# A grouped 3x3 convolution as minimal filtering along rows, on a Trainium2 core

### What does this kernel compute?

```python
y = jnp.einsum('bchw,kc->bkhw', x, w1) + b1[None, :, None, None]      # 256 -> 128 channels
y = jax.nn.relu(_bn_nchw(y, g1, be1))
y = lax.conv_general_dilated(y, w2, window_strides=(1, 1), padding=[(1, 1), (1, 1)],
        feature_group_count=P, ...)                                   # 3x3, 32 groups of 4 channels
y = y + b2[None, :, None, None]
y = jax.nn.relu(_bn_nchw(y, g2, be2))                                 # statistics over all pixels
y = jnp.einsum('bphxy,pch->bpcxy', y.reshape(B, P, H_DIM, Hh, Ww), w3) + b3[None, :, :, None, None]
y = jax.nn.relu(_bn_paths(y, g3, be3))
x = _bn_nchw(jnp.sum(y, axis=1) + x, g4, be4)                         # then layer 1: attention
```

### What does the change do?

A unit is now a pair of images by 8 output rows (14 units instead of 28 chunks), and each pair of output rows is made from four combinations of its four input rows: row 0 less row 2, row 1 plus row 2, row 2 less row 1, row 1 less row 3. GpSimd forms these from a padded FP32 image into which ACT rectifies directly; ACT rounds them to the high part and DVE subtracts for the low part. The three rows of the weights become four, so there are 12 taps in place of 9, but each combination has 3 taps of 3 products and covers 4 row pairs of two images (448 columns): 36 products for a unit of 896 outputs. A unit fills four PSUM banks. ACT copies the first with the bias added, and DVE combines it with the other three into the even and odd rows and takes two statistics. Differences and banks have two slots.

```diff
-            pool.memset(y1_hi[:, :, :, :].bitcast(F32), 0.0).then_inc(pad_zeroed, 1)
-            pool.memset(y1_lo[:, :, :, :].bitcast(F32), 0.0).then_inc(pad_zeroed, 1)
+            pool.memset(y1_p[:, :, :, :], 0.0).then_inc(pad_zeroed, 1)
+
+            for u in range(UNITS):
+                j, pair = u // 2, slice(u % 2 * 2, u % 2 * 2 + 2)
+                d, r = d_f[u % 2], j * ROWS
+                pool.wait_ge(y1_act, 2 * min(j + 2, NCH) - 1 + u % 2)
+                if u >= 2:
+                    pool.wait_ge(y1_split, u - 1)
+                pool.tensor_tensor(d[:, :, 0:ROWS], y1_p[:, pair, r:r + ROWS],
+                                   y1_p[:, pair, r + 2:r + 2 + ROWS], ALU.subtract)\
+                    .then_inc(d_made, 1)
+                odd, even = (y1_p[:, pair, r + k:r + k + ROWS - 1:2] for k in (1, 2))
+                pool.tensor_tensor(d[:, :, ROWS:ROWS + 4], odd, even, ALU.add).then_inc(d_made, 1)
+                pool.tensor_tensor(d[:, :, ROWS + 4:DROWS], even, odd, ALU.subtract)\
+                    .then_inc(d_made, 1)
...
-            with act.Fori(0, NCH) as j:
-                for b in range(BATCH):
-                    act.wait_ge(conv2_done, j * BATCH + b + 1)
-                    A(chunk_of(b, j), ps[:, b, 0:CHUNK], ACT.Identity, bias=c1("b2"))\
-                        .then_inc(y2_stored, 1)
...
+            def relu_one(j, q):
+
+                pair = slice(2 * q, 2 * q + 2)
+                A(y1_p[:, pair, j * ROWS + 1:(j + 1) * ROWS + 1, 1:1 + IMG],
+                  y_raw[:, pair, j * CHUNK:(j + 1) * CHUNK].rearrange("p b (r c) -> p b r c", c=IMG),
+                  ACT.Relu, bias=c1("bias1"), scale=c1("scale1")).then_inc(y1_act, 1)
+
+            for j in range(2):
+                for q in range(2):
+                    relu_one(j, q)
+            for u in range(UNITS + 1):
+                if u < UNITS:
+                    act.wait_ge(d_made, 3 * (u + 1))
+                    if u >= 2:
+                        act.wait_ge(conv2_done, DIFFS * (u - 1))
+                        act.wait_ge(y1_split, u - 1)
+                    A(d_hi[u % 2][:, :, :, :], d_f[u % 2][:, :, :, :], ACT.Copy).then_inc(y1_hi_done, 1)
+                    if u // 2 + 2 < NCH:
+                        relu_one(u // 2 + 2, u % 2)
+                if u:
+                    act.wait_ge(conv2_done, DIFFS * (u - 1) + 1)
+                    if u >= 3:
+                        act.wait_ge(m_read, DIFFS * (u - 2))
+                    A(m_one[(u - 1) % 2][:, :, :, :],
+                      ps[:, DIFFS * ((u - 1) % 2), 0:CHUNK].rearrange("p (b r c) -> p b r c", b=2, c=IMG),
+                      ACT.Identity, bias=c1("b2")).then_inc(m_copied, 1)
...
+            for u in range(UNITS + 1):
+                if u < UNITS:
+                    dve.wait_ge(y1_hi_done, u + 1)
+                    if u >= 2:
+                        dve.wait_ge(conv2_done, DIFFS * (u - 1))
+                    dve.tensor_tensor(d_lo[u % 2][:, :, :, :], d_f[u % 2][:, :, :, :],
+                                      d_hi[u % 2][:, :, :, :].bitcast(F32), ALU.subtract)\
+                        .then_inc(y1_split, 1)
+                if u:
+                    v, j, at = u - 1, (u - 1) // 2, (u - 1) % 2
+                    one, both, diff = (t[at][:, :, :, :] for t in (m_one, m_sum, m_diff))
...
+                    dve.wait_ge(m_copied, v + 1)
+                    dve.wait_ge(conv2_done, DIFFS * v + 2)
+                    dve.tensor_tensor(both, m[1], one, ALU.add).then_inc(m_read, 1)
+                    dve.tensor_tensor(diff, one, m[1], ALU.subtract).then_inc(m_read, 1)
+                    dve.wait_ge(conv2_done, DIFFS * v + 3)
+                    dve.wait_ge(m_read, DIFFS * v + 1)
+                    dve.tensor_tensor(rows[:, :, :, 0], m[2], both, ALU.add).then_inc(m_read, 1)
+                    dve.wait_ge(conv2_done, DIFFS * v + 4)
+                    dve.wait_ge(m_read, DIFFS * v + 2)
+                    dve.tensor_tensor(rows[:, :, :, 1], m[3], diff, ALU.add).then_inc(m_read, 1)
+                    dve.wait_ge(m_read, DIFFS * v + 4)
+                    for b in (2 * at, 2 * at + 1):
+                        dve.bn_stats(stats_at(0, j * BATCH + b), chunk_of(b, j)).then_inc(y2_stats, 1)
...
-            def conv2(j, b, rows_ready):
-                pe.wait_ge(y1_split, BATCH + rows_ready)
-                pe.wait_ge(y2_stored, j * BATCH + b + 1)
-                pairs = []
-                for t in range(TAPS):
...
+            for u in range(UNITS):
+                pe.wait_ge(y1_split, u + 1)
+                if u >= 2:
+                    pe.wait_ge(m_read, DIFFS * (u - 1))
+                for k in range(DIFFS):
+                    pairs = []
+                    for dx in range(3):
+                        t = 3 * k + dx
+                        hi, lo = (differences(s[u % 2], k)[:, :, :, dx:dx + IMG] for s in (d_hi, d_lo))
+                        pairs += [(taps_hi[:, t], hi), (taps_hi[:, t], lo), (taps_lo[:, t], hi)]
+                    out = ps[:, DIFFS * (u % 2) + k, 0:CHUNK].rearrange("p (b r c) -> p b r c", b=2, c=IMG)
+                    products(out, pairs).then_inc(conv2_done, 1)
```

More of the change, by code:

```diff
@@ L30 @@
 PADW = IMG + 2
-TAPS = 9
+DIFFS = 4
+TAPS = 3 * DIFFS
+DROWS = 2 * ROWS
+UNITS = 2 * NCH
 EPS = 1e-5
@@ L181, in conv_attention_kernel @@
     pad_at = [cursor[0], cursor[0] + BATCH * PADW * PADW * 4]
-    y1_hi = place("y1_hi", [PART, BATCH, PADW, PADW], F32R)
-    y1_lo = place("y1_lo", [PART, BATCH, PADW, PADW], F32R)
+    y1_p = place("y1_p", [PART, BATCH, PADW, PADW])
+    cursor[0] += BATCH * PADW * PADW * 4
+    dwide = 2 * DROWS * PADW * 4
+    d_f, d_hi, d_lo = ([place(f"d_{t}{i}", [PART, 2, DROWS, PADW], F32 if t == "f" else F32R,
+                              at=pad_at[1] + (2 * q + i) * dwide) for i in range(2)]
+                       for q, t in enumerate(("f", "hi", "lo")))
+    taps_f = place("taps_f", [PART, TAPS, PART], at=pad_at[1] + 6 * dwide)
+    assert 6 * dwide + TAPS * PART * 4 <= BATCH * PADW * PADW * 4
     y2_hi = place("y2_hi", [PART, BATCH, PIX], F32R, at=pad_at[0])
@@ L201, in conv_attention_kernel @@
     x_ring = place("x_ring", [PART, BATCH, HALVES, CHUNK])
-    y1_f = place("y1_f", [PART, BATCH, CHUNK], at=ring_at)
+    m_one, m_sum, m_diff = ([place(f"m_{t}{i}", [PART, 2, 4, IMG], at=ring_at + (2 * q + i) * CHUNK * 4)
+                             for i in range(2)] for q, t in enumerate(("one", "sum", "diff")))
     y2_c = place("y2_c", [PART, BATCH, CHUNK], at=ring_at)
     y2_t = place("y2_t", [QSUB, 2, 4, PART + 1], at=ring_at + BATCH * CHUNK * 4)
-    taps_f = place("taps_f", [PART, TAPS, PART])
+    w2_u = place("w2_u", [PART, HDIM * TAPS])
+    w2_s = place("w2_s", [PART, HDIM * 3])
     taps_hi = place("taps_hi", [PART, TAPS, PART], F32R)
     taps_lo = place("taps_lo", [PART, TAPS, PART], F32R)
-    l0_end = cursor[0]
+    l0_end = max(cursor[0], bufs_at + 12 * HALVES * CHUNK * 4)
     w1_n = place("w1_n", [PART, CIN], at=tmp_at)
-    w2_n = place("w2_n", [PART, HDIM * TAPS], at=tmp_at + 1024)
+    w2_n = place("w2_n", [PART, HDIM * 9], at=tmp_at + 1024)
     w3_n = place("w3_n", [PART, HALVES, PATHS * HDIM], at=tmp_at + 2048)
@@ L333, in conv_attention_kernel @@
     y1_split = sem("y1_split")
+    d_made = sem("d_made")
+    m_copied = sem("m_copied")
+    m_read = sem("m_read")
     conv2_done = sem("conv2_done")
-    y2_stored = sem("y2_stored")
     y2_stats = sem("y2_stats")
@@ L782, in root @@
                 act.wait_ge(var_ready, k + 1)
-            for free, n in ((y1_stored, BATCH), (y2_stored, BATCH), (y2_turned, BATCH),
+            for free, n in ((y1_stored, BATCH), (y2_turned, BATCH),
                             (act_read, N_ACT), (s_stats, 2 * HALVES * SUMS), (s_evac, ONE), (o_evac, ONE)):
@@ L802, in _ @@
             act.wait_ge(bn1_ready, 1)
-            with act.Fori(0, NCH) as j:
-                for b in range(BATCH):
[L805 to L809, removed]
-                    act.wait_ge(conv2_done, j * BATCH + b + 1)
-                    A(chunk_of(b, j), ps[:, b, 0:CHUNK], ACT.Identity, bias=c1("b2"))\
-                        .then_inc(y2_stored, 1)
+            act.wait_ge(pad_zeroed, 1)
+            def relu_one(j, q):
[22 more added lines that the diff above has]
+                      ACT.Identity, bias=c1("b2")).then_inc(m_copied, 1)
             root(1)
@@ L980, in copy @@
                 return dve.tensor_copy(dst, src)
-            for free, n in ((y1_split, BATCH), (y2_t_ready, BATCH), (dve_read, N_DVE - ALONE),
+            for free, n in ((y2_t_ready, BATCH), (dve_read, N_DVE - ALONE),
                             (proj_lo, USLACK), (sub_done, ONE),
@@ L992, in _, with taps_of @@
             dve.wait_ge(weights_loaded, 16 * N_WEIGHTS)
+            def taps_of(t, n):
+                return t[:, :].rearrange("p (i y x) -> p i y x", y=n, x=3)
```

(30 more changed lines are left out.)

### What did one profiled run look like?

How to read it: one execution, slowest core, us unless ns; L and a number is a source line. 1 busy time by engine, 2 the same in 40 slices (tenths; PEclk the granted TensorE clock), 3 DMA queues, 4 the chain that set the end, 5 groups by cost and what they waited for, 6 DMA issues and landing times.

```text
span 2951.1 us, 47079 instructions
## 1 busy us (share of the span) xinstructions
PE 2760.2 (94%) x12823; PEld 2335.4 (79%) x12823; DVE 2229.8 (76%) x3328; ACT 1691.4 (57%) x3102; POOL 1534.6 (52%) x1043
## 2 busy tenths in 40 slices
PE   7998588888888899999999999999999999999997
PEld 3887355665555799999898999889988988899995
DVE  3414799999999577787857877776877786677777
ACT  4313545555555566666656666656666665666665
POOL 3005899999998034445514544442444452344545
PEclk9999698888897999999999999999999999999999
DMA  6000222222222621111231111142111124000100
GB/s 194 0 0 4 60 72 76 72 65 78 75 65 90 210 66 45 44 56 62 88 113 63 53 54 44 56 130 77 63 56 44 44 75 150 14 26 25 37 13 19
DMA packets 127217, 189.90 MB, mean 64 GB/s; under 512 B 23378, under 2 KB 116882, under 8 KB 127122
## 3 DMA queue, kind: packets, MB, share of 16 engines
q1 hardware_dynamic: 127122, 188.75, 20.3%
HBM read 117.99 MB, written 51.38 MB: 57 GB/s over the span
## 4 chain that ended last, share of the span: by engine, by line
PE 75%; issue 11%; DVE 9%; ACT 2%; POOL 1%; DMA 1%; SPq 1%; DVEq 1%; POOLq 0%; ACTq 0%
PE ps L1327 74%; DVE buf L1141 5%; DVE p_lo L1211 1%; POOL buf L726 1%; DVE p_f L1278 1%; ACT path_w L832 1%; DMA xq_lo<-lo_spill 1%; DMA x_ring<-in_x 0%; SPq L463 0%; PE ps L1575 0%; DVEq L1130 0%; PE ps L1416 0%; POOL o_buf L751 0%; ACT p_hi L931 0%; ACT dull L851 0%
## 5 line engine op out<-in xcount | busy, mean ns | idle before, releaser
L763 POOL TENSOR_TENSOR p_sum<-p_f,p_sum 128x448 f32<-128x448 f32 (+1 forms) x644 | 761.4, 1182 | 676.3 <-DVE p_lo L1211 674.1
L1327 PE MATMUL ps<-staged,path_w 98*128 98x448 f32 x1792 | 549.2, 447 | 109.8 <-DVE buf L1141 81.7
L1204 DVE TENSOR_TENSOR row_max<-ps,row_max 128x448 f32<-128x448 f32 (+1 forms) x644 | 398.6, 619 | 316.8 <-ACT scores L904 316.1
L1141 DVE SCALAR_TENSOR_TENSOR buf<-ps,buf 128x896 f32<-128x896 f32 x615 | 620.3, 1080 | 16.4 <-PE ps L1327 13.2
L1327 PEld LDWEIGHTS ps<-staged,path_w 98*128 98x128 f32 x1792 | 368.5, 226 | 290.3 <-DVE buf L1141 232.3
L931 ACT ACTIVATE p_hi<-p_f 128x448 fp32r<-128x448 f32 (+1 forms) x700 | 404.1, 577 | 331.9 <-PE ps L1327 327.5
L1211 DVE TENSOR_TENSOR p_lo<-p_f,p_hi 128x448 fp32r<-128x448 f32 (+1 forms) x700 | 546.9, 782 | 2.7 <-ACT p_hi L931 0.9
L1327 PE MATMUL ps<-p_hi,v_hi 128*128 128x448 f32 (+1 forms) x1400 | 523.8, 374 | 19.1 <-DVE p_lo L1211 18.5
L726 POOL TENSOR_TENSOR buf<-buf,buf 128x896 f32<-128x896 f32 x243 | 513.3, 2112 | 33.6 <-ACT buf L861 14.3
L1327 PE MATMUL ps<-xq_hi,t_hi 128*128 (+3 forms) x1400 | 528.1, 377 | 1.3 <-DVE t_lo L1193 1.3
L1327 PE MATMUL ps<-p_lo,v_hi 128*128 128x448 f32 (+1 forms) x1400 | 513.1, 366 | 0.0
(11 more groups left out here) (180 smaller groups left out, 2779.5 us busy)
## 6 DMA issues: line engine op xcount, KB each, us to landing
xq_hi<-hi_spill SPq DMA_DIRECT2D x43, 448.0 KB, 4.0
xq_lo<-lo_spill SPq DMA_DIRECT2D x43, 448.0 KB, 4.6
x_ring<-in_x SPq DMA_DIRECT2D x28, 448.0 KB, 4.3
staged<-y_hi SPq DMA_DIRECT2D x224, 56.0 KB, 1.9
x_again<-in_x SPq DMA_DIRECT2D x28, 448.0 KB, 3.5
s_spill<-buf SPq DMA_DIRECT2D x28, 448.0 KB, 3.2
x_res<-s_spill SPq DMA_DIRECT2D x28, 448.0 KB, 4.1
out<-o_buf SPq DMA_DIRECT2D x28, 448.0 KB, 2.9
```

The lines of the kernel that those rows point to most:

```text
L763: pool.tensor_tensor(p_sum[0:m, :], p_f[0:m, i % FRING], (p_f[0:m, 0] if i == 1 else p_sum[0:m, :]), ALU.add)\
L1141: dve.scalar_tensor_tensor(acc, ps[:, s:s + 2, 0:CHUNK], 0.0, acc if i or like else x_again[0][:, :, :], ALU.max, ALU.add).then_inc(dve_re ...
L1204: dve.tensor_tensor(row_max[0:m, :], ps[0:m, i % SRING, 0:CHUNK], scores[0:m, 0] if i == 1 else row_max[0:m, :], ALU.max)\
L1327: return nc.tensor.matmul(out, lhsT, rhs, start=start, stop=stop)
```

### What were the times without the change?

| | before |
|---|---|
| time, median of 3 | 2952.13 us |
| profiled execution | 2952.8 us, span 2951.1 us |
| mean granted TensorE clock | 0.955 |
| busy: PE, DVE, ACT, GpSimd (POOL) | 2760.2, 2229.8, 1691.4, 1534.6 us |
| chain that ended last: PE, issue, DVE | 75%, 11%, 9% |

### What happened to the run time?

Run time went down by 1.6%.

The kernel after the change takes 2905.14 us, the median of four runs (2902.91 to 2908.19), beside 2952.93 us before (2950.18 to 2954.68): 47.8 us less, a ratio of 0.9836 with a 95% interval from 0.9824 to 0.9849. The forecast was 2908 us, between 2896 and 2930.

What follows compares the result with a forecast made beforehand. The prediction took TensorE's products to set the convolution's pace, other engines keeping up. It summed 2952.1 - 52.5 + 4.5 + 0.7 + 0.5, about 2905 us, and with some DVE slip 2908 us, between 2896 and 2930.

Steps and rivals of the forecast that it cites:

- The main cause: Convolution on TensorE: 504 products in place of 756, 252 fewer, taking 52.5 us off the path.
- Their price per piece: TensorE in the convolution: each product costs 0.208 us, from 192 products in a busy 40 us stretch.
- The slower start: Before the convolution's first product: a first chain of about 13 to 14 us, 4 to 5 us more than before.
- The end and the setup: Last unit's combination and two statistics add some 0.7 us; three more taps in the setup add 0.5 us.
- DVE near its limit: Convolution units: DVE needs 5.9 to perhaps 7 us of 7.5 us; some slip moves about 2905 to 2908 us.
- The other side: Convolution: GpSimd needs over 11 us per unit, TensorE starves, kernel about 2965 us; chance of slower 0.07.

### Why was the prediction right, and where it was off?

**The main cause.** The convolution's length is the number of products times their distance on TensorE, which is busy without a gap between the first and the last, before the change and after it. 756 products became 504. From the first to the last product the stage went from 160.76 to 109.01 us, 51.75 us less, and the kernel from 2952.9 to 2905.1 us. Leaving 252 products out of the old kernel, with nothing else changed, took it to 2906.0 us (a new wait of TensorE for ACT's copy, 4.25 us, and the lower clock behind it, 1.6 us, kept it from 2900); forming 252 more in the new kernel took it to 2961.0 us, about 4 us more than its trace explains. So the number of products, in either structure, accounts for the difference to within that wait and a few us.

**Their price per piece.** The prediction took it from a stretch of the trace in which TensorE was never idle (192 products in 40 us, 0.208 us), and not from the mean duration of a product, 377 ns, which overlaps with its neighbours; that would have promised 95 us. The distance is 0.2099 us in the old kernel (728 distances from 85.95 to 238.77 us) and 0.2128 us in the new one (359 distances from 112.98 to 189.37 us). So 252 fewer give 52.9 us, and the 504 that are left give back 504 x 0.0029 = 1.5 us. The start gives 0.3 us more: in both kernels TensorE, idle for 9.5 and 12.1 us before, begins at the lower level of its clock, 1.2 GHz: the first 11 to 13 products stand 0.37 us apart, and the granted clock between 80 and 90 us is 0.85 before and 0.77 after the change. That costs 2.3 us in the old kernel and 2.0 us in the new. Together that is 51.7 us, as measured; 52.5 us had been forecast.

**The slower start, mis-sized.** It was put at 4 to 5 us more, from a first chain of 13 to 14 us. The chain from the first activation to the first product takes 11.52 us where it took 8.91: 2.6 us more. Its terms as they were given add up to 11.1 to 13.4 us and not to 13 to 14. The three activations took 3.28 us until GpSimd began, within their 2.7 to 3.6; GpSimd took 4.05 us where 4.4 to 5.8 had been given, the rounding 1.75 us in place of 1.9, and the subtraction 2.23 us in place of 2.1.

**The end and the setup, mis-sized.** The last unit's combination and statistics were put at 0.7 us more; the last product stood 4.60 us ahead of the next stage and now 4.82, 0.2 us more. The setup was put at 0.5 us: ACT's rounding of the turned taps, just ahead of the first activation, takes 1.57 us for 12 taps where it took 1.25 us for 9, 0.3 us more. The moment of the first activation can't show that, as it lies at 66.7 to 69.1 us in the six kernels profiled.

**DVE near its limit: the wrong step.** About 3 us were added because DVE, at 5.9 to 7 us in a unit of 7.5 us, might hold TensorE up. It doesn't. It needs 5.75 us. (Its subtraction was put at 2.1 us, and took 2.11 us, though the row of the old kernel, 628 ns for 448 elements, scales to 2.6 us.) Two more combinations of 0.62 us in each unit left the unit at 7.66 us and the stage's length where it was, 125.3 us. The 0.1 us by which a unit is longer than 36 of the old products lies in the distances of the products, as TensorE is busy throughout: those from the 22nd to the 33rd of each unit stand about 0.22 us apart, the others 0.21. They do so in the last unit too, when GpSimd has been idle since 167.4 us, so it isn't GpSimd; what it is was not tried.

**The other side.** Slower was given if GpSimd needed over 11 us for a unit. It needs 4.5 us: rows at a distance of two cost it no more per element than contiguous ones (464 elements in 1.0 us, 928 contiguous ones in 2.17 us), and only two of its sums began while DVE's subtraction ran, each about 1.9 us longer than the others of their kind.

Together: the start was 1.9 us too dear, DVE's slip 3 us, the end and the setup 0.7 us, and the products 0.75 us too generous. By the measured terms the time would be 2952.1 - 51.75 + 2.6 + 0.2 + 0.3, about 2903.5 us. The runs have 2905.1 us, 1.6 us more, which is within the few us by which runs of a kernel differ. That the sum without DVE's slip, about 2905 us, meets the measured time so closely is therefore partly luck.

### What carries over to other kernels?

Where an engine is busy without a gap, price a change in its work by the distance between its operations in such a stretch, not by their mean duration, and then list what the other engines do in one unit beside the unit's new length. A transform that trades products for element-wise work is limited by that list. Here it fits: beside 36 products, in each 7.66 us, there are 4.5 us of GpSimd, 3.5 us of ACT and 5.8 us of DVE, with two slots for the differences and the banks. And an experiment that adds instructions is to be read by its stage's own moments, not by the kernel's time alone: 28 more operations on DVE lengthened the kernel by 14 us, and their own stage not at all.

### What did the runs show of the hardware that was not expected?

**Instructions elsewhere.** 28 more operations of 2 elements each in DVE's stream, with their waits, took the new kernel from 2905.1 to 2917.0 us, and the time goes in a stage whose code is unchanged: with them its loop pauses some 3 us at five places, one pass apart, and the kernel loads 75 packets on one instruction queue in place of 50. The Trainium skill, page "Runtime: NRT & Kernel Launch", section "Instruction fetch mechanics", says that a taken branch to a place outside the window of instructions that is held has to load them first; pauses one pass apart agree with it. That the pauses are such loads, and of which engine's loop, was not isolated; in each of the five DVE pauses first, for 2.25 to 2.37 us, and TensorE waits for DVE.

**GpSimd behind DVE.** One sum of GpSimd over 464 elements took 2.85 us in place of 1.00: it began 0.25 us after DVE's subtraction for the low part (d_lo), whose two sources both lie in SBUF, and ended 0.87 us after it. The same happened in the next unit (2.87 us). Beside DVE's combinations, which have one source in PSUM, GpSimd's operation kept its length:

```profile
117.26 2.17 POOL L710 TENSOR_TENSOR d_f<-y_p 128x928 f32<-128x928 f32 x1 [3.56 <-DVE d_lo L1100]
117.58 0.61 DVE L1113 TENSOR_TENSOR m_diff<-m_one,ps 128x448 f32<-128x448 f32 x1
```

The Trainium skill, page "SBUF — State Buffer", section "SBUF: two separate sides", says that DVE and GpSimd share a pair of ports as an exclusive lock when a DVE operation has two SBUF inputs, and that the later one blocks until the first is done; both observations agree with it. In the steady state GpSimd waits for d_lo anyway, so it cost nothing here.
